# Score-times-value matmuls of a transformer block, grouped by two heads instead of one

### Which function is being tuned?

```python
h = concat(patchify(x) @ W.T + b, txt) + positions
Q, K, V = split_heads(layernorm(h) @ Wq, Wk, Wv)      # 6 heads, 128 wide for Q and K, 64 for V
scores = einsum('bihd,bjhd->bhij', xpos(Q), xpos(K)) * 128 ** -0.5
scores = scores * decay_mask                          # causal, no softmax
out = einsum('bhij,bjhv->bihv', scores, V)            # the part that the change moves
h = h + (groupnorm(out) * silu(layernorm(h) @ Wg)) @ Wo
h = h + experts(layernorm(h))                         # 8 experts, 2 chosen, and a shared one
```

### What was edited?

`mix` now takes a chunk of two heads (c) and an image. For image b it runs both heads' matmuls, one head behind the other. The odd heads' masked scores go to a second buffer, the tile `normed`, which is idle at that time. In TensorE's list the `mix` of a chunk stands where that of its odd head stood; `spread.2` moves ahead of `score.3.0`. The other engines' lists are the same, and the semaphore of the value matmuls counts chunks instead of heads.

```diff
--- before.py
+++ after.py
@@ -127,9 +127,9 @@
     up.0.0  project.0  project.1  up.0.1  route  project.2  project.3  up.0.2  project.4  project.5  up.0.3
     up.1.0  project.6  up.1.1  up.1.2  project.7  up.1.3  project.8  up.2.0  project.9  project.10  project.11
     up.2.1  project.12  project.13  up.2.2  project.14  project.15  score.0.0  up.2.3  score.0.1  combine
-    up.3.0  mix.0.0  mix.0.1  score.1.0  score.1.1  up.3.1  spread.1  mix.1.0  mix.1.1  score.2.0  score.2.1
-    up.3.2  mix.2.0  mix.2.1  score.3.0  spread.2  score.3.1  spread.3  up.3.3  mix.3.0  mix.3.1  score.4.0
-    score.4.1  up.4.0  mix.4.0  mix.4.1  score.5.0  score.5.1  up.4.1  mix.5.0  mix.5.1  spread.4  up.4.2
+    up.3.0  score.1.0  score.1.1  up.3.1  spread.1  mix.0.0  mix.0.1  score.2.0  score.2.1
+    up.3.2  spread.2  score.3.0  score.3.1  spread.3  up.3.3  mix.1.0  mix.1.1  score.4.0
+    score.4.1  up.4.0  score.5.0  score.5.1  up.4.1  mix.2.0  mix.2.1  spread.4  up.4.2
     gate_in.0  up.4.3  gate_in.1  head_sums  gate_in.2  up.5.0  spread.5  up.5.1  up.5.2  up.5.3  up.6.0
     embed.0  up.6.1  up.6.2  up.6.3  attn_out.0  attn_out.1  spread.6  embed.1  down.0.0  down.0.1  turn_2
     down.1.0  turn_1  down.1.1
@@ -246,6 +246,12 @@
         gn = sb("gn", [P, 8, 2 * HVC])
         lg = sb("lg", [P, 5, CH * E])
         few = sb("few", [P, 6, CH * G])
+
+        normed_flat = normed[:, :, :].rearrange("p c d -> p (c d)")
+
+        def prob_of(h, b):
+
+            return prob[:, b, :] if h % 2 == 0 else normed_flat[:, b * SC:(b + 1) * SC]
 
         cmp = prob[:, :, :].rearrange("p b s -> p (b s)")[:, 0:2 * CH * E * E]
         comb = sb("comb", [P, CH, E1])
@@ -577,11 +583,11 @@
             def value(p, c):
                 act.wait_ge(s_proj, nth(QKV, p, 2 * H + c))
                 if c == 0 and later(p):
-                    act.wait_ge(s_pv, nth(2 * H, p, -1))
+                    act.wait_ge(s_pv, nth(H, p, -1))
                 nc.scalar.activation(val[:, c, :], psA[:, c, 0:HV], ACT.Copy).then_inc(s_val, 1)
 
             def retained(p, c):
-                act.wait_ge(s_pv, nth(2 * H, p, 4 * c + 3))
+                act.wait_ge(s_pv, nth(H, p, 2 * c + 1))
                 nc.scalar.activation(ret(c), psA[:, 3 - c % 2, 0:TT], ACT.Copy).then_inc(s_ret, 1)
 
             def gate_tanh(p, c):
@@ -783,9 +789,9 @@
             def masked(p, h, b):
                 n = 2 * h + b
                 dve.wait_ge(s_score, nth(2 * H, p, n))
-                if h > 0 or later(p):
-                    dve.wait_ge(s_pv, nth(2 * H, p, n - 2))
-                nc.vector.tensor_tensor(prob[:, b, :], psA[:, b, 0:SC], mask[:, h, :], ALU.mult).then_inc(s_prob, 1)
+                if h > 1 or later(p):
+                    dve.wait_ge(s_pv, nth(H, p, 2 * (h // 2 - 1) + b))
+                nc.vector.tensor_tensor(prob_of(h, b), psA[:, b, 0:SC], mask[:, h, :], ALU.mult).then_inc(s_prob, 1)
 
             def row_stats(p, c):
                 dve.wait_ge(s_ret, nth(HVC, p, c))
@@ -1076,21 +1082,22 @@
                 nc.tensor.matmul(psA[:, b, T:SC], k[:, t0 + SECOND:t0 + T], q[:, t0 + P:t0 + T],
                                  start=True, stop=True).then_inc(s_score, 1)
 
-            def mix(p, h, b):
-                c = h // 2
+            def mix(p, c, b):
                 bank = psA[:, 3 - c % 2, :]
-                rows = slice(64 * (h % 2), 64 * (h % 2) + 64)
-                v = slice(h * DV, (h + 1) * DV)
-                if h % 2 == 0 and b == 0:
+                if b == 0:
                     if c < 2:
                         pe.wait_ge(s_val, nth(CH, p, CH - 1))
                     else:
                         pe.wait_ge(s_ret, nth(HVC, p, c - 2))
-                pe.wait_ge(s_prob, nth(2 * H, p, 2 * h + b))
-                nc.tensor.matmul(bank[rows, b * T:(b + 1) * T], val[:, 2 * b, v], prob[:, b, 0:T],
-                                 start=True, stop=False)
-                nc.tensor.matmul(bank[rows, b * T + P:(b + 1) * T], val[:, 2 * b + 1, v], prob[:, b, T:SC],
-                                 start=False, stop=True).then_inc(s_pv, 1)
+                pe.wait_ge(s_prob, nth(2 * H, p, 4 * c + 2 + b))
+                for h in (2 * c, 2 * c + 1):
+                    for k in range(2):
+                        cols = slice(b * T, (b + 1) * T) if k == 0 else slice(b * T + P, (b + 1) * T)
+                        seen = slice(0, T) if k == 0 else slice(T, SC)
+                        rows = slice(64 * (h % 2), 64 * (h % 2) + 64)
+                        last = nc.tensor.matmul(bank[rows, cols], val[:, 2 * b + k, h * DV:(h + 1) * DV],
+                                                prob_of(h, b)[:, seen], start=(k == 0), stop=(k == 1))
+                last.then_inc(s_pv, 1)
 
             def head_sums(p):
                 pe.wait_ge(s_ret, nth(HVC, p, HVC - 1))
```

### Where does the old version spend its time?

One profiled execution on the slowest core, in us unless ns is written; L12 is line 12 of the kernel. 1 busy time (PEld: TensorE's weight loads), 2 busy tenths in 40 slices (PEclk: granted clock), 3 DMA queues, 4 the chain that ended last, 5 costly groups with the idle time before them and its releaser, 6 DMA issues.

```text
span 3039.3 us, 50954 instructions
## 1 busy us (share of the span) xinstructions
PE 2969.9 (98%) x15872; PEld 2596.7 (85%) x15872; DVE 2274.1 (75%) x5237; ACT 1282.4 (42%) x2381; POOL 947.6 (31%) x808
## 2 busy tenths in 40 slices
PE   5899999999999999999999999999999999999998
PEld 4788888888888888888888888888888888888887
DVE  4677777777777777777777777787777777777875
ACT  3333444433444334444334443344443344443443
POOL 2232323323333323333233333232332332332331
PEclk8999999999999999999999999999999999999999
DMA  5000000000000000000000000000000000000000
GB/s 163 17 22 4 19 21 21 21 21 1 20 21 21 21 4 17 21 21 21 21 1 20 21 21 21 4 17 21 21 21 21 1 20 21 21 21 5 17 5 10
DMA packets 73206, 61.64 MB, mean 20 GB/s; under 512 B 3805, under 2 KB 71256, under 8 KB 73176
## 3 DMA queue, kind: packets, MB, share of 16 engines
q1 hardware_dynamic: 73176, 61.27, 6.8%
HBM read 50.00 MB, written 11.26 MB: 20 GB/s over the span
## 4 chain that ended last, share of the span: by engine, by line
PE 54%; issue 23%; DVE 14%; POOL 5%; ACT 1%; DVEq 0%; SPq 0%; DMA 0%; POOLq 0%; ACTq 0%
PE psA L1075 6%; PE psA L1090 6%; PE psF L998 5%; PE psA L1026 4%; PE psF L1002 4%; PE psF L1001 4%; PE psF L999 4%; PE psF L1000 4%; DVE qk L774 3%; POOL swap L495 3%; PE psA L1076 3%; PE psA L1092 2%; PE psA L1113 2%; PE psF L1174 2%; DVE qk L781 2%
## 5 line engine op out<-in xcount | busy, mean ns | idle before, releaser
L495 POOL TENSOR_TENSOR swap<-swap,rot_tab 128x458 f32<-128x458 f32 x384 | 489.4, 1278 | 548.2 <-ACT swap L575 548.2
L524 POOL TENSOR_TENSOR gT<-gT,glu 128x458 f32<-128x458 f32 x192 | 208.0, 1083 | 1215.1 <-ACT gT L630 630.7
L641 ACT ACTIVATE glu<-psF,b 128x458 f32<-128x458 f32 (+1 forms) x448 | 284.2, 642 | 252.3 <-PE psF L1002 219.3
L788 DVE TENSOR_TENSOR prob<-psA,mask 128x330 f32<-128x330 f32 x384 | 192.2, 501 | 251.4 <-PE psA L1076 237.3
L998 PE MATMUL psF<-x2A_hi,wA_hi 128*128 128x458 f32 (+2 forms) x896 | 367.9, 411 | 2.6 <-DVE b L703 2.6
L943 DVE SCALAR_TENSOR_TENSOR glu<-psF,b,glu 128x458 f32<-128x458 f32 (+1 forms) x448 | 307.8, 687 | 72.7 <-PE psF L1002 66.7
L574 ACT ACTIVATE swap<-psA 64x458 f32<-64x458 f32 x384 | 211.4, 551 | 294.5 <-DVE qk L781 170.7
L1001 PE MATMUL psF<-x2B,wB_hi 128*128 128x458 f32 (+2 forms) x896 | 335.0, 374 | 0.0
L1002 PE MATMUL psF<-x2B_z,wB_lo 128*128 128x458 f32 (+2 forms) x896 | 334.5, 373 | 0.0
L999 PE MATMUL psF<-x2A_hi,wA_lo 128*128 128x458 f32 (+2 forms) x896 | 332.6, 371 | 0.0
L1000 PE MATMUL psF<-x2A_lo,wA_hi 128*128 128x458 f32 (+2 forms) x896 | 331.6, 370 | 0.0
(11 more groups left out here) (156 smaller groups left out, 6030.7 us busy)
## 6 DMA issues: line engine op xcount, KB each, us to landing
patch<-in_patches SPq DMA_DIRECT2D x32, 1176.0 KB, 8.7
out<-outp SPq DMA_DIRECT2D x64, 96.0 KB
out<-outp SPq DMA_DIRECT2D x64, 75.8 KB
hid<-in_txt SPq DMA_DIRECT2D x64, 24.0 KB, 1.7
gT<-in_w_stack SPq DMA_DIRECT2D x4, 289.0 KB, 7.0
qk<-in_w_stack SPq DMA_DIRECT2D x2, 576.0 KB, 6.4
qk<-in_w_stack SPq DMA_DIRECT2D x4, 288.0 KB, 6.2
mask<-in_c_mask SPq DMA_DIRECT2D x1, 990.0 KB, 6.5
```

The costliest lines, as they stand in the source:

```text
L495: nc.gpsimd.tensor_tensor(s, s, rot_tab[:, k:k + 1, :].to_broadcast([P, 2, T]), ALU.mult).then_inc(s_sin, 1)
```

### How long did it take before?

| | |
|---|---|
| time, median of 3 runs | 3039.1 us (3037.22 to 3039.53) |
| span of the profiled execution | 3039.3 us; the three runs took 3039.53, 3039.1 and 3037.22 |
| TensorE (PE) busy | 2969.9 us, 98% |
| weight loads (PEld) | 2596.7 us, 85% |
| VectorE (DVE) | 2274.1 us, 75% |
| ScalarE (ACT) | 1282.4 us, 42% |
| GpSimd (POOL) | 947.6 us, 31% |
| granted TensorE clock, in 40 slices | 0.8 in the first, 0.9 or more in all others |
| value matmuls (L1090, L1092) | 221.0 + 129.8 us, 768 passes each |

### Did it help?

Change in run time: -4.4%.

The changed kernel takes 2905.5 us (median of four runs, 2904.7 to 2907.0) against 3039.3 us before (also of four): a ratio of 0.956, with a 95% interval of 0.955 to 0.958. That is 134 us less, four times the 32 us of the forecast and outside its range. TensorE still sets the time.

The account below looks back on a forecast made before the run. The prediction took TensorE to bound the kernel and subtracted only the vanished block ends, 3 x 0.33 x 32 = 32 us, from 3039 us, giving 3007 us. It predicted 3006 us, with a range of 2974 to 3021.

Parts of the forecast that it names:

- TensorE bounds the kernel: Whole kernel: TensorE is busy for 98% of the span and holds the chain of waits between score and value matmuls.
- a block costs 0.14 us at its entry and 0.19 at its exit: Ends of each visit to the value matmuls: 0.33 us a block, three fewer in each of 32 pairs, 32 us saved.
- the merged blocks wait little for the second head's mask: Merged first block: VectorE could finish the first mask near 1543.75, before TensorE arrives near 1544.0, so new waits are small.
- The overlap of two heads: Value matmuls of neighbouring heads in different column halves: no term in the 3007 us sum, 24 us more if passes overlap.
- the rival: Nine hand-overs a pair: one head's last 101-column pass runs beside the next head's first, 24 us more, 2983 us; chance 0.3.
- The strongest way to end slower: Merged blocks and scores wait for masks: 2.1 us a pair lost against 1 saved, about 3074 us; chance of slower 0.05.

### Why was the prediction wrong?

**Where the 134 us come from.** 102 us of them are two heads' value matmuls running beside each other in the two column halves of TensorE (the even head's results go to PSUM rows 0 to 63, the odd head's to 64 to 127); 32 us are block ends that vanished. With both heads put into the same half, in an otherwise unchanged stream, the kernel took 3007.8 us, 102 us more than the changed kernel (2905.5) and 32 less than the kernel before (3040.1 when timed again beside it). From the chain of waits: two heads, each a block of its own, used to add 2 x 1.27 us, and 0.19 more to the score piece behind the first of them (0.58 instead of 0.39); a block of two heads now adds 1.33. That is 2.73 - 1.33 = 1.40 us, and 1.40 x 96 = 134 us.

**That TensorE bounds the kernel, so that what leaves its stream is the gain: right.** Its busy time fell by 135.6 us and the time by 134. Nothing behind it took the gain back.

**That a block costs 0.14 us at its entry and 0.19 at its exit, three vanish per pair, and 32 us with them: right.** Grouping with both heads in one half gave 32.3 us (3040.1 - 3007.8). In the other direction, splitting two of the three blocks of each pair cost 19 us (2924.4 against 2905.5), 0.30 for each split, where 0.33 was forecast. The Trainium skill, TensorEngine Tiling (Array Packing), Key Properties, says that a change of the tiling mode drains the engine and a change of the tile alone doesn't. The runs agree: within a block the passes of the two halves start 0.01 us apart without a gap between them, while the ends between 128x64 and 128x128 cost some 0.3 us together.

**That the merged blocks wait little for the second head's mask: right.** The value matmuls waited 0.2 us in the whole span.

**The overlap of two heads, put at nothing in the sum and at 24 us in a rival: this step failed.** The sum that gave 3007 us held that the saving must be the price of entering and leaving blocks, since no matmul is removed; overlap had no term in it. The prediction had the right mechanism as its rival, with a chance of 0.3 as no row showed two halves adjacent, but let only the last 101-column pass of one head run beside the next head's first. On that ground one pass of 0.085 us was to be had at each of nine hand-overs a pair, 24 us, and the rival came to 2983 us. This sizing takes the stream for a line in which an odd head's pass starts no earlier than the even head's last. In the trace of the changed kernel the odd head's first pass, behind four passes of the even head in the program, starts 0.01 us after the even head's first. The two halves run for the whole image, and the term that was sized at 24 us measures 102. The low end of the range, 2974 us, lay only 9 us below that rival.

The Trainium skill, TensorEngine Tiling (Array Packing), Key Properties, says that different tiles can load and multiply in parallel; the runs agree, and show it to be the larger part here, 102 of 134 us. The Trainium skill, TensorE: Matmul & The Clock Gate, The mechanism, says that matmuls start and end strictly in the order of the program. The trace of the changed kernel differs in the starts: three passes that stand ahead in the program start 0.23, 0.43 and 0.52 us later than the odd head's first (1400.09, 1400.29 and 1400.38 against 1399.86). For passes in different column halves the measurement decides; within one half the order of the program held in every stretch shown here.

**What the trace of before could have told.** It could not show overlap, as no two neighbours there fill different halves. But it gave a bound: without the entry, one head's value passes for both images take 0.39 + 0.17 + 0.39 + 0.17 = 1.12 us, 2.24 for two heads, so a full overlap is worth at most 1.12 x 96 = 108 us, 2899 us together with the 32. With the two heads' matmuls alternating the kernel took 2899.7 us, so the bound is nearly reached. Where no overlap leads to 3007 us and a full one to 2899, a range that ends at 2974 was too narrow.

**The strongest way to end slower,** waits for masks in the merged blocks and at the scores (0.7 us a block, 3074 us in all), didn't come. In one stretch of the trace, VectorE ends the second head's two masks (0.89 us from 1392.46) at 1393.35, while TensorE is in the expert matmuls that stand between (from L1004 on), and the block starts at 1393.79:

```profile
1392.46 0.89 DVE L794 TENSOR_TENSOR normed<-psA,mask 128x330 f32<-128x330 f32 x2
...
1392.54 0.48 PE L1004 MATMUL psF<-x2A_hi,wA_hi 128*128 128x458 f32 x1
...
1393.79 0.41 PE L1098 MATMUL psA<-prob,val 128*64 128x229 f32 x1
```

### What carries over to other kernels?

Where a matmul fills half of TensorE's columns, look first for a second one that can fill the other half and stand beside it in the stream, and price that by the whole of its stream time, not by the hand-over: here it was worth 102 of at most 108 us. Keep the partners near each other: with four passes of the other half ahead they ran side by side, with eight ahead half of it was lost (54 us by the chain of waits; the time rose by 62, with the price of an earlier wait); alternating them was 6 us better. Group what uses the same tile shape, since each run of 128x64 tiles among 128x128 ones cost some 0.3 us at its two ends here.

### What did the runs show of the hardware?

- Two 128x64 matmuls in different column halves stream at the same time, each at its full rate: successive passes of one half stand 0.24 and 0.20 us apart (1399.85, 1400.09, 1400.29) with the other half running, and an image's four take 0.61 us (1399.85 to 1400.46), as long as the first four took when both heads were put into one half and nothing ran beside them (1434.94 to 1435.55).
- A pass can overtake passes of the other half that stand ahead of it in the program. Four ahead did not hold it up (0.01 us behind); with eight ahead it started 0.59 to 0.63 us late, when the fifth of them did.
- Two images of the same head, in the same half but in different PSUM columns, stand one behind the other; so do two heads in the same half and the same PSUM rows (2.39 us a block instead of 1.33).
- The semaphore wait between a block's two images, already satisfied, left no gap: the second image's first pass starts 0.08 us behind the first image's last even pass (1400.38 to 1400.46), and successive 101-column passes of one half stand 0.09 apart (1400.29 to 1400.38).
